# A fused adaptive layer, router and expert FFN on one core: memsets between the sends of the tail, logits turned by identity, and a layer cut into quarters

## The chip, the cores and the metric

The kernel runs on one core of one Trainium2 chip. The metric is the device time of one execution in microseconds (us). Three timed runs of the kernel before took 1132.72, 1134.52 and 1136.23 us; the median, 1134.52 us, is the time before. A separate, profiled execution took 1131.16 us, of which 1129.3 us lie between its first and last instruction (the span). All rows below come from that execution.

A core has five engines that run side by side, each through its own list in order: TensorE (PE; PEld is its weight load), VectorE (DVE), ScalarE (ACT), GpSimd (POOL) and SyncE (SP). They wait for one another by semaphores. Here SP issues the plain transfers and POOL the indirect ones, whose row addresses come from a tile of indices.

## The reference, cut to what matters

```python
y = gelu(x @ W.T + fc_bias + b + lowrank(x, u, v))       # 16 x 512 tokens of 512 numbers
prob = softmax(y @ w_router + b_router)                  # 16 experts
mask = the 4 largest of prob, per token
h = relu(y @ w1[e].T + b1[e])                            # expert e: 512 -> 128
out = x + sum over the 4 chosen e of (h @ w2[e]) + b2    # 128 -> 512
```

A token's output needs only its four experts, so the kernel sorts tokens by expert and multiplies tiles of tokens that share one expert.

## The kernel before, in words

**Stages.** The 8192 tokens are 64 *slots* of 128, four slots to a *batch*. The program counts slots `s` from 0 to 102, and every engine walks the same count, each doing its part of each slot.

- *Layer* (`s` below 64): PE multiplies the slot (12 products for the matrix, split into high and low parts, and one for the low-rank term and the bias), ACT applies gelu into a row buffer, PE turns the rows (`turn_batch`), and every second slot `router` makes logits. Per batch, `turn_logits` brings the logits to one token per partition, DVE does softmax and top 4 (`choose`, `choose_rest`), PE ranks the tokens of each expert (`ranks`) and DVE computes four row addresses per token (`place`).
- *Scatter*: POOL writes each slot's 128 rows four times into `xg`, a list per expert in device memory: `place_rows`, four indirect transfers per slot, at `s` = slot + 7.
- *Tiles*: 72 tiles; 49 hold 512 rows of one expert, the others two halves of 256. Tile `j` is worked on at `s = j + 30` (`LAG`). SP loads it from `xg`; PE turns it in four chunks (`turn_tile`), ACT and DVE split each chunk into a high and a low part (`take_tile`), PE does the first product (`ffn1`, 12 multiplications of 512 columns) into the one bank `hid`, ACT and DVE make the hidden layer, and in the next slot PE does the second product (`ffn2`, three multiplications a chunk). ACT copies result chunks 0 and 2, DVE 1 and 3.
- *Send*: POOL scatters the result chunks of tile `j` into `yt`, four indirect transfers, at `s = j + 32` (`send`).
- *Final sum*: when every send has landed, SP loads the four parts of each token from `yt`, DVE adds them to `x` and `b2`, and SP stores the output.

So slots 0 to 30 have the layer alone (and the first loads), slots 31 to 63 layer and tile together, slots 64 to 102 tiles alone.

**Order on POOL.** POOL's list is written out by slot: the four transfers of `place_rows`, then the four of `send` (the other way round in each batch's last slot). Behind each transfer stands a memset. `rest` clears 320 numbers a partition (80 from slot 71 on) and waits only for the memset before it. `stop`, from `PACED` on (slot 77, tile 45), clears 4 numbers and then waits for that same memset; it stands once in a tile, behind the second chunk.

```python
                if j + LAG + 2 < PACED:
                    rest(j + LAG + 2)
                elif c == 1:
                    stop()
```

**Buffers that couple the engines.** Results go to up to six buffers (`result_buffers`): 0 and 1, 2 (`yspare`, which lies on the upper half of `w2l`) up to tile `SPARE`, 3 from tile 36, 4 from 39 and 5 from 43, the last two until 54. ACT and DVE fill a buffer when its earlier sends have landed. The rests of slots up to 70 clear a part of `w2l` (expert 15's place). From tile 46 on the second product reads weights split ahead of time (`presplit_w2`); DVE writes their low parts into `w2l` in the order `PRESPLIT`, in slots 67 to 72 and 75 to 76, and for expert 15 first waits for all rests up to slot 70.

**Layer slots with tiles.** On PE a slot from 31 to 63 reads: layer (13 multiplications), router or not, `turn_batch` of the slot before, `ffn1`, and then four times `turn_tile` and `ffn2`. ACT does gelu and the copy of the turned batch first, then the hidden layer and the chunks. `lowrank_in` (the 8 multiplications of the low-rank term, into `hid`) stands at the start of a batch's first slot.

Of the kernel before, what the change touches and what calls it, by code (L numbers as in the profile page):

```python
# [5 lines left out]
P = 128  # L6
NB = 16
NTOK = 512
D = 512
NE = 16  # L10
# [20 lines left out]
PRE = 46  # L31
SPARE = 40
MORE = 36, 39, 43, 55
# [3 lines left out]
REST = 320  # L37
PACED = SLOTS + 13
PRESPLIT = [*range(8), *range(12, NE), *range(8, 12)]

# [134 lines left out]
def adaln_ffn(nc, xT, xrow, fvT, fuT, cond, fc, wT, wrT, br, w1T, b1T, w2T, b2R, outT):  # L175
    with ExitStack() as ctx:
# [3 lines left out]
        def sem(name):  # L180
# [32 lines left out]
        wrz = sb("wrz", [P, KC, 2 * NE], F32)  # L213
        sumk = sb("sumk", [P, NE], F32)
        lmax = sb("lmax", [P, 4], F32)
# [81 lines left out]
        s_gr = [sem(f"s_gr_{n}") for n in range(2)]  # L297
        g_z, g_id, g_up, g_tok, g_k, g_s, g_pace = (
            sem(n) for n in ("g_z", "g_id", "g_up", "g_tok", "g_k", "g_s", "g_pace"))
        p_z, p_w, p_r, p_lt, p_rk, p_cnt, p_pos, p_tn, p_f1, p_y = (  # L300
# [13 lines left out]
        def _(sp):  # L314
# [89 lines left out]
            for s in range(LAG + NTILE):  # L404
                b, q = divmod(s, 4)
                j = s - LAG
                if s + 6 < SLOTS:
                    load_x(s + 6)
                if q == 2 and b + 1 < NB:
                    load_u(b + 1)  # L410
                if q == 2 and b + 2 < NB:
                    load_v(b + 2)
                if 2 <= s < 2 + NE:
                    sp.dma_start(w1f[:, s - 2, :], w1T[s - 2]).then_inc(s_ws, 16)
                    sp.dma_start(w2f[:, s - 2, :], w2T[s - 2]).then_inc(s_ws, 16)
                if LAG <= s < LAG + 3 * NE and (s - LAG) % 3 == 0:
                    e = (s - LAG) // 3
                    sp.dma_start(xg[e * LREG:e * LREG + HALF, :],
                                 xrow.rearrange("r d -> (r d)")[0:HALF * W].rearrange("(r d) -> r d", d=W)
                                 ).then_inc(s_pad, 16)  # L420
                if j in (-4, -2):
                    load_tile(j // 2 + 2)
                if 2 <= j + 2 < NTILE:
                    load_tile(j + 2)
                if q == 1 and 2 <= b <= NB + 1:
                    store_tiles(b - 2)
                if s == SLOTS + 16:
                    sp.wait_ge(p_tn, TURN_BATCH[SLOTS - 1] + 1)
                    sp.wait_ge(v_ix, NB)
                    sp.wait_ge(v_p2, NE)  # L430
                    sp.wait_ge(v_w2, PRE)
                    sp.wait_ge(p_lt, NB)
                    sp.wait_ge(v_u, NB)
                    sp.dma_start(b2f[:, :], b2R).then_inc(s_b2, 16)
                if s == SLOTS + 16 + 8:
                    for n in (4, 5):
                        sp.wait_ge(s_y[n], results_sent(max(i for i in range(NTILE) if result_buffer(i) == n)))
                if SLOTS + 16 <= s < SLOTS + 16 + EARLY:
                    load_sum(s - SLOTS - 16)
# [42 lines left out]
        def _(pool):  # L482
# [31 lines left out]
            pool.iota(order[:, :], [[1, 2]], base=0, channel_multiplier=2).then_inc(g_k, 1)  # L514
            pool.memset(sumk[:, :], 0.0).then_inc(g_s, 1)
            for k in range(KC):
                pool.wait_ge(g_s, k + 1)
                pool.affine_select(out=sumk[:, :], in_=sumk[:, :], compare_op=ALU.not_equal, fill=1.0, base=-2 * NE * k,
                                   pattern=[[-1, NE]], channel_multiplier=1).then_inc(g_s, 1)

            paced = [0]

            def rest(s):

                if paced[0] > 0:
                    pool.wait_ge(g_pace, paced[0])
                idle = w2l[:, NE - 1, 0:REST].bitcast(F32) if s < SLOTS + 7 else rep[:, :, :].rearrange("p q e -> p (q e)")
                pool.memset(idle, 0.0).then_inc(g_pace, 1)  # L528
                paced[0] += 1
# [19 lines left out]
            def place_halves():  # L549
                pool.wait_ge(v_tb, NB + 1)  # L550
                pool.wait_ge(s_tb, 16 * NB)
                for h in range(2):
                    pool.indirect_dma_start(out=table.rearrange("r (h f) -> (r h) f", h=2),
                                            out_offset=bass.IndirectOffsetOnAxis(ap=thalf[:, h:h + 1], axis=0),
                                            in_=hval[:, h, :], in_offset=None).then_inc(s_th, 16)

            def send(j, c):
# [9 lines left out]
                if j + LAG + 2 < PACED:  # L567
                    rest(j + LAG + 2)
                elif c == 1:
                    stop()  # L570
# [16 lines left out]
        def _(act):  # L587
# [130 lines left out]
            for s in range(LAG + NTILE + 1):  # L718
# [18 lines left out]
                if s == KC:  # L737
                    take_batch(s - 1)
                if s < SLOTS:
                    gelu(s)  # L740
                if s == 1:
                    act.wait_ge(s_br, 48)
                if 1 <= s <= SLOTS and s != KC:
                    take_batch(s - 1)
                if j == NTILE - 1:
                    result(j - 1, 0)
                if 0 <= j < NTILE:
                    hidden(j, expert[j])
                if j == NTILE - 1:
                    split_hidden(j)  # L750
# [3 lines left out]
                for c in range(4):  # L754
# [6 lines left out]
                    if s > SLOTS and 0 <= j - 1 and j != NTILE - 1 and c in (2, 3) and 2 * c - 4 < chunks(j - 1):  # L761
                        result(j - 1, 2 * c - 4)
                if q == 3 and b + 1 < NB:
                    split_u(b + 1)
# [4 lines left out]
        def _(dve):  # L769
# [77 lines left out]
            def choose(b):  # L847
                lgs = rps[:, 256:256 + 4 * NE].rearrange("p (q e) -> p q e", q=4)
                dve.wait_ge(p_lt, b + 1)
                step(dve.tensor_reduce(lmax[:, :], lgs, AX.X, ALU.max))  # L850
                dve.tensor_tensor(lsub[:, :, :], lgs, lmax[:, :].unsqueeze(2).broadcast_to([P, 4, NE]),
                                  ALU.subtract).then_inc(v_sub, 1)
# [136 lines left out]
            def presplit_w2(n):  # L989
# [4 lines left out]
                if e == NE - 1:  # L994
                    dve.wait_ge(g_pace, 4 * SLOTS + 4 * (SLOTS + 5 - LAG))
                if e == 8:
# [162 lines left out]
        def _(pe):  # L1159
# [15 lines left out]

            def layer(s):
                b, q = divmod(s, 4)
                cols = slice(q * P, (q + 1) * P)
                if s >= 2:
                    pe.wait_ge(a_gel, s - 1)  # L1180
                for k in range(KC):
                    if s == 0:
                        pe.wait_ge(v_wl, k + 1)
                    for a, h in ((HI, HI), (HI, LO), (LO, HI)):
                        pe.matmul(lay[s % 2][:, :], xs[:, b % 2, k, h, cols], wls[:, k, a, :],  # L1185
                                  start=(k == 0 and a == HI and h == HI), stop=False)
                pe.wait_ge(v_u, b + 1)
                pe.wait_ge(v_z, b + 1)
# [36 lines left out]
            def turn_logits(b):  # L1225

                pe.wait_ge(v_lg, b + 1)
                pe.wait_ge(g_s, KC + 1)
                for q in range(4):
                    last = pe.matmul(rps[:, 256 + q * NE:256 + (q + 1) * NE], lgT[:, q * P:(q + 1) * P], sumk[:, :],  # L1230
                                     start=True, stop=True)
                last.then_inc(p_lt, 1)
# [102 lines left out]
            for s in range(LAG + NTILE + 1):  # L1335
                b, q = divmod(s, 4)
                j = s - LAG
                if s < SLOTS:
                    if q == 0:
# [70 lines left out]
```

## Time and profile before

| | |
|---|---|
| profiled execution, its span | 1131.16 us, 1129.3 us |
| runs | 1132.72, 1134.52, 1136.23 us |
| busy PE, DVE, ACT, POOL | 855.0, 857.7, 575.6, 729.1 us |
| POOL in 192 to 600 us | 364.93 us of 408 |
| PE in 192 to 600 us | 395.19 us of 408 |
| PE in 760 to 905 us | 142.07 us of 145 |
| DMA engines in 973 to 1129 us | 0.99 busy, 420 GB/s |

A busy share is an average over stages that have different limits. The time of POOL's next transfer starts is what tells most on POOL: the gap between a transfer and the next holds the memset and the wait, and a row's bracket names what ended an engine's idle time. "issue" there means that the engine waited for nothing that the profile shows.

### The profile page before, as it was taken

To read this page: it belongs to the slowest core of one execution; us is meant where nothing else is said; L and a number is where in the kernel's file an instruction comes from. 1 tells how busy PE (TensorE), PEld (TensorE's weight loads), DVE (VectorE), ACT (ScalarE), POOL (GpSimd) and SP (SyncE) were. 2 spreads that over 40 slices of the span, in tenths; PEclk is the share of its full clock that TensorE was granted. 3 is DMA by queue.
4 is the path that set the end of the run, shared out by engine and by line. 5 is a ranking of instruction groups with operands and counts; after the bars stand their busy time and mean duration, and the time that the engine had idled before them with its cause. 6 is when DMAs were issued, how large, how long until landed. Compare 5 with 4: busy or idle time off the path is not lost.

```text
span 1129.3 us, 18685 instructions
## 1 busy us (share of the span) xinstructions
PE 855.0 (76%) x4893; PEld 678.7 (60%) x4893; DVE 857.7 (76%) x2175; ACT 575.6 (51%) x1061; POOL 729.1 (65%) x1038
## 2 busy tenths in 40 slices
PE   8999977999899999999999877999999920000000
PEld 6777755877677787777777655788888810000000
DVE  4567656787677877777579975878999759977777
ACT  5555544766566775756477764766766700000000
POOL 1588888889888888888889898755556530000000
PEclk9999998999899999999999997999999965555555
DMA  5698668988898898889778877999987599999998
GB/s 190 236 358 302 245 244 340 304 309 291 289 303 302 300 300 309 289 291 321 270 270 313 312 279 257 343 320 344 319 291 251 196 345 417 430 425 432 429 429 375
DMA packets 103241, 354.88 MB, mean 314 GB/s; under 512 B 29961, under 2 KB 29961, under 8 KB 92384
## 3 DMA queue, kind: packets, MB, share of 16 engines
q1 hardware_dynamic: 59616, 217.22, 55.3%
q0 software_dynamic: 43424, 136.37, 30.6%
q8 instruction: 41, 0.67, 0.2%
q14 instruction: 64, 0.52, 0.1%
q10 hardware_dynamic: 96, 0.10, 0.0%
HBM read 200.47 MB, written 169.65 MB: 328 GB/s over the span
## 4 chain that ended last, share of the span: by engine, by line
PE 42%; POOL 22%; DMA 16%; DVE 10%; issue 6%; ACT 3%; ACTq 1%; SPq 0%; POOLq 0%; DVEq 0%
DMA w2l<-yt 9%; POOL xg L544 9%; PE hid L1294 8%; PE lay L1185 8%; POOL yt L563 7%; PE yps L1327 7%; POOL w2l L528 6%; PE trn L1279 5%; PE hid L1299 4%; DVE stx L1040 3%; DMA tabi<-table 2%; DMA xg<-grow,ix 2%; DMA outT<-ys 2%; PE hid L1171 1%; PE trn L1206 1%
## 5 line engine op out<-in xcount | busy, mean ns | idle before, releaser
L544 POOL DMA_INDIRECT xg<-grow,ix x224 | 224.9, 1004 | 71.0 <-issue 36.0
L817 DVE TENSOR_TENSOR gsb<-trn,gsb 128x512 fp32r<-128x512 f32 x239 | 160.8, 686 | 106.2 <-ACT gsb L643 104.1
L563 POOL DMA_INDIRECT yt<-ys,ids x170 | 179.0, 1053 | 62.5 <-issue 28.3
L1185 PE MATMUL lay<-w2l,xs 128*128 128x512 f32 x768 | 190.0, 396 | 0.0
L1279 PE MATMUL trn<-idf,gr 128*128 128x128 f32 x956 | 148.8, 280 | 24.4 <-ACT stx L635 11.3
L528 POOL MEMSET w2l<- 128x320 f32 x412 | 161.5, 392 | 0.1
L1185 PEld LDWEIGHTS lay<-w2l,xs 128*128 128x128 f32 x768 | 141.7, 189 | 29.4 <-DVE w2l L788 0.2
L1279 PEld LDWEIGHTS trn<-idf,gr 128*128 128x128 f32 x956 | 117.6, 143 | 64.3 <-DVE gsb L817 17.4
L643 ACT ACTIVATE gsb<-trn 128x512 fp32r<-128x512 f32 x239 | 142.9, 598 | 20.6 <-PE trn L1279 19.9
L1294 PE MATMUL hid<-gsb,w1c 128*128 128x512 f32 (+1 forms) x576 | 130.7, 369 | 2.2 <-DVE w1c L985 1.5
L671 ACT ACTIVATE hv<-hid,b1c 128x512 f32<-128x512 f32 (+1 forms) x94 | 52.7, 585 | 140.6 <-PE hid L1299 130.4
L1327 PE MATMUL yps<-w2c,hh 128*128 128x512 f32 x330 | 120.0, 445 | 2.5 <-DVE hl L1008 2.1
L1294 PEld LDWEIGHTS hid<-gsb,w1c 128*128 128x128 f32 x576 | 93.3, 189 | 28.5 <-ACT gsb L643 14.7
L626 ACT ACTIVATE grow<-lay 128x512 f32<-128x512 f32 x56 | 33.5, 598 | 100.7 <-DMA xg<-grow,ix 55.9
L1299 PE MATMUL hid<-gsb,w1c 128*128 128x512 f32 (+1 forms) x288 | 68.6, 361 | 12.0 <-DVE gsb L817 12.0
L1327 PE MATMUL yps<-w2c,hl 128*128 128x512 f32 x165 | 66.4, 402 | 0.0
L1299 PEld LDWEIGHTS hid<-gsb,w1c 128*128 128x128 f32 x288 | 49.9, 191 | 20.6 <-DVE gsb L817 12.4
L563 POOL DMA_INDIRECT yt<-yspare,ids x52 | 54.1, 1041 | 8.5 <-issue 8.2
L563 POOL DMA_INDIRECT yt<-stx,ids x40 | 43.9, 1097 | 24.1 <-ACT stx L702 6.7
L795 DVE TENSOR_TENSOR xs<-stx,xs 128x512 fp32r<-128x512 f32 x64 | 44.0, 691 | 16.2 <-ACT xs L599 15.6
L1327 PEld LDWEIGHTS yps<-w2c,hh 128*128 128x128 f32 x330 | 51.2, 196 | 4.4 <-DVE hl L1008 2.8
L985 DVE TENSOR_TENSOR w1c<-w1f,w1c 128x512 fp32r<-128x512 f32 x72 | 49.6, 689 | 3.0 <-issue 1.4
(243 smaller groups left out, 1809.6 us busy)
## 6 DMA issues: line engine op xcount, KB each, us to landing
gr<-xg SPq DMA_DIRECT2D x49, 1056.0 KB
xs<-yt SPq DMA_DIRECT2D x16, 2048.0 KB, 19.5
w2l<-yt SPq DMA_DIRECT2D x15, 2048.0 KB, 19.5
gr<-xg SPq DMA_DIRECT2D x45, 528.0 KB
stx<-xT SPq DMA_DIRECT2D x64, 256.0 KB, 4.1
outT<-ys SPq DMA_DIRECT2D x31, 512.0 KB, 20.4
xg<-xrow SPq DMA_DIRECT2D x16, 528.0 KB
w2f<-xrow SPq DMA_DIRECT2D x16, 512.0 KB, 12.4
```

The source lines that it names most:

```text
L528: pool.memset(idle, 0.0).then_inc(g_pace, 1)
L544: pool.indirect_dma_start(out=xg, out_offset=bass.IndirectOffsetOnAxis(ap=ix[:, row_buffer(b), q, k:k + 1], axis=0), in_=grows[row_buffer( ...
L563: pool.indirect_dma_start(out=yt, out_offset=bass.IndirectOffsetOnAxis(ap=ids[:, j % 8, c:c + 1], axis=0), in_=yss[result_buffer(j)][:, c, ...
L643: act.activation(gsb[:, :, HI, c * P:(c + 1) * P], turned[TURN_BANK[n]][:, :].rearrange("p (k t) -> p k t", k=KC), ACT.Copy).then_inc(a_tn, 1)
L671: act.activation(hv[:, h * n:(h + 1) * n], hid[:, h * n:(h + 1) * n], ACT.Relu, bias=b1c[:, bass.DynSlice(e[h], 1)]).then_inc(a_hv, 1)
L817: dve.tensor_tensor(gsb[:, :, LO, c * P:(c + 1) * P], turned[TURN_BANK[n]][:, :].rearrange("p (k t) -> p k t", k=KC), gsb[:, :, HI, c * P: ...
L985: dve.tensor_tensor(w1x[h][:, LO, :], w1f[:, bass.DynSlice(e, 1), :].rearrange("p a d -> p (a d)"), w1x[h][:, HI, :].bitcast(F32), ALU.sub ...
L1185: pe.matmul(lay[s % 2][:, :], xs[:, b % 2, k, h, cols], wls[:, k, a, :], start=(k == 0 and a == HI and h == HI), stop=False)
L1279: last = pe.transpose(turned[TURN_BANK[n]][:, k * P:(k + 1) * P], gr[:, j % 2, c, k * P:(k + 1) * P], idf[:, :])
L1294: pe.matmul(hid[:, cols], w1x[h][:, a, k * P:(k + 1) * P], gsb[:, k, HI, cols], start=(h == 0 and k == 0 and a == HI), stop=False)
L1299: last = pe.matmul(hid[:, cols], w1x[h][:, HI, k * P:(k + 1) * P], gsb[:, k, LO, cols], start=False, stop=(h == len(parts) - 1 and k == KC ...
L1327: last = pe.matmul(second_out[RESULT_BANK[n]][:, :], hx[:, c * P:(c + 1) * P], w[a], start=(i == 0), stop=(i == 2))
```

## The change

1. POOL, tail: a memset with a wait (`stop`) stands behind every send from tile 46 on, not behind one in four from tile 45 on. The rests from slot 69 on clear 320 numbers of `fu` (before: 80 of `rep`, from slot 71 on), and the two transfers of `place_halves` get a rest each. SP waits for these rests before it loads `b2` into `fu`, one slot later than before.
2. Buffer 2 is used up to tile 38, not 40. `PRESPLIT` puts expert 15 last, and its wait covers rests up to slot 68. By this rule the last tile in buffer 2 is 35, and expert 8, which waits for it, comes in slot 72.
3. `turn_logits` turns all 128 rows by the identity, and a new sum on DVE in `choose` adds the four parts (before: four small products with `sumk`, which did both).
4. In slots 31 to 63 PE does a quarter of the layer first, and one quarter behind each of the first three chunks; `turn_batch` moves behind `ffn1` (except in a batch's first slot), `lowrank_in` to the end of the slot before. On ACT gelu moves to the slot's end.

```diff
-SPARE = 40
+SPARE = 38
-PACED = SLOTS + 13
-PRESPLIT = [*range(8), *range(12, NE), *range(8, 12)]
+PACED = SLOTS + 14
+DUMP = SLOTS + 5
+PRESPLIT = [*range(8), *range(12, NE - 1), *range(8, 12), NE - 1]
...
-                if s == SLOTS + 16:
+                if s == SLOTS + 17:
+                    sp.wait_ge(g_pace, 4 * SLOTS + 4 * (PACED - LAG - 2) + 2)
...
-                idle = w2l[:, NE - 1, 0:REST].bitcast(F32) if s < SLOTS + 7 else rep[:, :, :].rearrange("p q e -> p (q e)")
+                if s == DUMP:
+                    pool.wait_ge(p_lt, NB)
+                idle = w2l[:, NE - 1, 0:REST].bitcast(F32) if s < DUMP else fu[:, 0:REST]
...
+                    rest(4 * (NB + 1) + 4)
...
-                elif c == 1:
+                else:
                     stop()
...
+                spread = LAG < s < SLOTS
+                if s < SLOTS and not spread:
                     gelu(s)
...
+                if spread:
+                    gelu(s)
...
-                    dve.wait_ge(g_pace, 4 * SLOTS + 4 * (SLOTS + 5 - LAG))
+                    dve.wait_ge(g_pace, 4 * (DUMP - 7) + 4 * (DUMP - LAG - 2))
...
-                    last = pe.matmul(rps[:, 256 + q * NE:256 + (q + 1) * NE], lgT[:, q * P:(q + 1) * P], sumk[:, :],
-                                     start=True, stop=True)
+                    last = pe.transpose(rps[:, q * P:(q + 1) * P], lgT[:, q * P:(q + 1) * P], idf[:, :])
...
+                if LAG < s < SLOTS:
+                    if q == 0:
+                        turn_batch(s - 1)
+                    layer(s, 0, 1)
+                    if q % 2 == 1:
+                        router(s - 2)
+                    ffn1(j)
+                    if q > 0:
+                        turn_batch(s - 1)
...
+                    for c in range(4):
+                        turn_tile(j + 1, c)
+                        ffn2(j - 1, c)
+                        if c < KC - 1:
+                            layer(s, c + 1, c + 2)
+                    if q == 3 and b + 1 < NB:
+                        lowrank_in(b + 1)
```

POOL's list at the start of the stops, before: the sends (`yt`) of tiles 44 (the last two, from `ys`), 45 (`grow`) and 46 (`stx`), with the memsets between them.

```order
L563 DMA yt<-ys,ids 32768x512
L528 MEMSET rep 128x80
L563 DMA yt<-ys,ids 32768x512
L528 MEMSET rep 128x80
L563 DMA yt<-grow,ids 32768x512 x2
L533 MEMSET pace 128x4
L563 DMA yt<-grow,ids 32768x512 x2
L563 DMA yt<-stx,ids 32768x512 x2
L533 MEMSET pace 128x4
```

The same place of POOL's list now: the last sends of tile 45 (from `stx`) and those of tile 46 (`ys`).

```order
L562 DMA yt<-stx,ids 32768x512
L526 MEMSET fu 128x320
L562 DMA yt<-stx,ids 32768x512
L526 MEMSET fu 128x320
L562 DMA yt<-ys,ids 32768x512
L531 MEMSET pace 128x4
L562 DMA yt<-ys,ids 32768x512
L531 MEMSET pace 128x4
L562 DMA yt<-ys,ids 32768x512
L531 MEMSET pace 128x4
```

No send of the tail follows another directly any more: 102 sends (25 tiles of four and one of two) have a stop behind them, where 27 of 106 had one.

PE's list in a first slot of a batch with layer and tile, before: `lowrank_in` (into `hid`), the layer (`lay`), `turn_batch` (from `grow`), `ffn1` (`hid`), and the first two chunks (`trn`, `yps`).

```order
L1171 MATMUL hid<-xs,w2l 96x512 x8
L1185 MATMUL lay<-w2l,xs 128x512 x12
L1190 MATMUL lay<-w2l 128x512
L1206 MATMUL trn<-idf,grow 128x128 x4
L1294 MATMUL hid<-gsb,w1c 128x512 x8
L1299 MATMUL hid<-gsb,w1c 128x512 x4
L1279 MATMUL trn<-idf,gr 128x128 x4
L1327 MATMUL yps<-w2c,hh 128x512 x2
L1327 MATMUL yps<-w2c,hl 128x512
L1279 MATMUL trn<-idf,gr 128x128 x4
```

The same slot now (`lowrank_in` is the last of the slot before).

```order
L1177 MATMUL hid<-xs,w2l 96x512 x8
L1215 MATMUL trn<-idf,grow 128x128 x4
L1192 MATMUL lay<-w2l,xs 128x512 x3
L1301 MATMUL hid<-gsb,w1c 128x512 x8
L1306 MATMUL hid<-gsb,w1c 128x512 x4
L1286 MATMUL trn<-idf,gr 128x128 x4
L1334 MATMUL yps<-w2c,hh 128x512 x2
L1334 MATMUL yps<-w2c,hl 128x512
L1192 MATMUL lay<-w2l,xs 128x512 x3
L1286 MATMUL trn<-idf,gr 128x128 x4
```

Nine of the layer's twelve multiplications left the place between `lowrank_in` and `ffn1`, and three of them stand between a chunk and the next.

## Rows read from the trace of the kernel before

**Rows 1.** Page, 40 slices of the span: busy tenths of POOL.
```profile
POOL 1588888889888888888889898755556530000000
```
**Rows 2.** POOL's waits from 50 to 700 us: us in total, times, longest.
```profile
POOL xg L544 <- issue: 40.2, 245, 0.2
POOL yt L563 <- issue: 26.3, 159, 0.3
```
**Rows 3.** Timeline of POOL: start us, us, instruction; first scatter, first send of slot 71.
```profile
40.24 1.32 POOL L544 DMA_INDIRECT xg<-grow,ix  x1 [34.33 <-DVE ix L891]
...
684.35 0.99 POOL L563 DMA_INDIRECT yt<-grow,ids  x1 [0.16 <-issue]
```
**Rows 4.** Page, costliest groups: the rests up to slot 70 (count, busy us, mean ns).
```profile
L528 POOL MEMSET w2l<- 128x320 f32 x412 | 161.5, 392 | 0.1
```
**Rows 5.** Chain of waits, in order of time (start us, us): layers of two successive batches.
```profile
344.69 2.73 PE lay L1185 x12
...
392.69 2.73 PE lay L1185 x12
```
**Rows 6.** Timeline of PE and DVE at a batch's first slot.
```profile
342.68 2.01 PE L1171 MATMUL hid<-xs,w2l 128*96 128x512 f32 x8
345.75 0.68 DVE L811 SCALAR_TENSOR_TENSOR w2l<-hid,w2l 32x512 fp32r<-32x512 f32 x1
347.85 2.09 PE L1294 MATMUL hid<-gsb,w1c 128*128 128x512 f32 x8
```
**Rows 7.** Waits of DVE and of PE, 600 to 700 us.
```profile
DVE w2l L998 <- POOL w2l L528: 13.0, 1, 13.0
PE hid L1299 <- DVE gsb L817: 12.0, 1, 12.0
```
**Rows 8.** Timeline of POOL: sends of tiles 45 and 46 with their stops.
```profile
720.83 0.99 POOL L563 DMA_INDIRECT yt<-grow,ids  x1 [0.30 <-issue]
721.78 0.15 POOL L533 MEMSET pace<- 128x4 f32 x1
722.90 0.99 POOL L563 DMA_INDIRECT yt<-grow,ids  x1 [0.98 <-POOL pace L533]
724.19 0.99 POOL L563 DMA_INDIRECT yt<-grow,ids  x1 [0.30 <-issue]
...
726.97 1.28 POOL L563 DMA_INDIRECT yt<-stx,ids  x1 [0.49 <-DVE stx L1024]
...
729.34 0.98 POOL L563 DMA_INDIRECT yt<-stx,ids  x1 [0.98 <-POOL pace L533]
```
**Rows 9.** Timeline of DVE beside the send at 726.97.
```profile
726.71 0.68 DVE L1008 TENSOR_TENSOR hl<-hv,hh 128x512 fp32r<-128x512 f32 x1
```
**Rows 10.** All that waited for the 27 stops: us in total, times.
```profile
  POOL yt L563: 24.6, 26
```
**Rows 11.** POOL's largest group from 720 to 918 us (count, busy us, mean ns, idle before).
```profile
L563 POOL DMA_INDIRECT yt<-ys,ids x58 | 63.1, 1088 | 44.1 <-ACT ys L702 13.8 <-DVE ys L1024 11.8 <-issue 10.5
```
**Rows 12.** Chain of waits: `ffn1` of tiles 49 and 70.
```profile
732.59 2.18 PE hid L1294 x16
...
895.06 2.17 PE hid L1294 x16
```
**Rows 13.** Timeline of POOL at the end; the chain's last send and its landing.
```profile
909.51 0.99 POOL L563 DMA_INDIRECT yt<-stx,ids  x1 [0.30 <-ACT stx L702]
911.39 0.98 POOL L563 DMA_INDIRECT yt<-stx,ids  x1 [0.78 <-POOL pace L533]
915.26 2.66 DMA yt<-ys,ids
```
**Rows 14.** Groups over the run: the logits' products, and a DVE pass over one PSUM bank.
```profile
L1230 PE MATMUL rps<-sumk,fu 128*128 128x16 f32 x128 | 16.0, 257 | 1.5 <-DVE fu L845 1.4
L845 DVE TENSOR_SCALAR fu<-rps,brc 128x512 f32<-128x512 f32 x16 | 12.0, 749 | 9.2 <-PE rps L1221 9.2
```
**Rows 15.** Busy time by engine in the final sum; the last three are PEclk, DMA share, GB/s.
```profile
973.00:1129.00 156.00, 0.00 (x0) 0.00 (x0) 121.89 (x104) 0.00 (x0) 0.00 (x0) 0.50 0.99 420
```

More of the change, by code:

```diff
@@ L213, in adaln_ffn @@
         wrz = sb("wrz", [P, KC, 2 * NE], F32)
-        sumk = sb("sumk", [P, NE], F32)
         lmax = sb("lmax", [P, 4], F32)
@@ L297, in adaln_ffn @@
         s_gr = [sem(f"s_gr_{n}") for n in range(2)]
-        g_z, g_id, g_up, g_tok, g_k, g_s, g_pace = (
-            sem(n) for n in ("g_z", "g_id", "g_up", "g_tok", "g_k", "g_s", "g_pace"))
+        g_z, g_id, g_up, g_tok, g_k, g_pace = (
+            sem(n) for n in ("g_z", "g_id", "g_up", "g_tok", "g_k", "g_pace"))
         p_z, p_w, p_r, p_lt, p_rk, p_cnt, p_pos, p_tn, p_f1, p_y = (
@@ L514, in _ @@
             pool.iota(order[:, :], [[1, 2]], base=0, channel_multiplier=2).then_inc(g_k, 1)
[L515 to L519, printed above, removed]
             paced = [0]
@@ L738, in _ @@
                     take_batch(s - 1)
-                if s < SLOTS:
+                spread = LAG < s < SLOTS
+                if s < SLOTS and not spread:
                     gelu(s)
@@ L742, in _ @@
                     act.wait_ge(s_br, 48)
-                if 1 <= s <= SLOTS and s != KC:
+                if 1 <= s <= SLOTS and s != KC and not (spread and q > 0):
                     take_batch(s - 1)
@@ L748, in _ @@
                     hidden(j, expert[j])
+                if spread and q > 0:
+                    take_batch(s - 1)
                 if j == NTILE - 1:
@@ L847, in choose @@
             def choose(b):
-                lgs = rps[:, 256:256 + 4 * NE].rearrange("p (q e) -> p q e", q=4)
+                lgs = lexp
                 dve.wait_ge(p_lt, b + 1)
-                step(dve.tensor_reduce(lmax[:, :], lgs, AX.X, ALU.max))
-                dve.tensor_tensor(lsub[:, :, :], lgs, lmax[:, :].unsqueeze(2).broadcast_to([P, 4, NE]),
+                step(dve.tensor_reduce(lgs[:, :, :], rps[:, :].rearrange("p (q k e) -> p q e k", q=4, k=KC)[:, :, 0:NE, :],
+                                       AX.X, ALU.add))
+                step(dve.tensor_reduce(lmax[:, :], lgs[:, :, :], AX.X, ALU.max))
+                dve.tensor_tensor(lsub[:, :, :], lgs[:, :, :], lmax[:, :].unsqueeze(2).broadcast_to([P, 4, NE]),
                                   ALU.subtract).then_inc(v_sub, 1)
@@ L1174, in lowrank_in, with layer @@
                 last.then_inc(p_z, 1)
-            def layer(s):
+            def layer(s, k0=0, k1=KC):
                 b, q = divmod(s, 4)
                 cols = slice(q * P, (q + 1) * P)
-                if s >= 2:
+                if s >= 2 and k0 == 0:
                     pe.wait_ge(a_gel, s - 1)
-                for k in range(KC):
+                for k in range(k0, k1):
                     if s == 0:
@@ L1186, in layer @@
                                   start=(k == 0 and a == HI and h == HI), stop=False)
+                if k1 < KC:
+                    return
                 pe.wait_ge(v_u, b + 1)
@@ L1227, in turn_logits @@
                 pe.wait_ge(v_lg, b + 1)
-                pe.wait_ge(g_s, KC + 1)
                 for q in range(4):
-                    last = pe.matmul(rps[:, 256 + q * NE:256 + (q + 1) * NE], lgT[:, q * P:(q + 1) * P], sumk[:, :],
-                                     start=True, stop=True)
+                    last = pe.transpose(rps[:, q * P:(q + 1) * P], lgT[:, q * P:(q + 1) * P], idf[:, :])
                 last.then_inc(p_lt, 1)
@@ L1337, in _ @@
                 j = s - LAG
+                if LAG < s < SLOTS:
[7 more added lines that the diff above has]
+                        turn_batch(s - 1)
+                    if q == 3:
+                        counts(b - 1)
+                    for c in range(4):
[5 more added lines that the diff above has]
+                        lowrank_in(b + 1)
+                    if q == 1:
+                        turn_logits(b - 1)
+                    if q == 2:
+                        ranks(b - 1)
+                    continue
                 if s < SLOTS:
```

## The prediction

> **What bounds the kernel now.** I read the 40 slices first, then POOL's waits, then its timeline, then the chain of waits at the end. In the slices POOL stands at 8 or 9 tenths from the third slice to the 25th [rows 1]; a reader might take that for an engine with a tenth to spare. The list of its waits says otherwise: from 50 to 700 us it waited for nothing but "issue", 66.5 us in 404 gaps of about 0.16 us, one before each transfer [rows 2]. So POOL never had to wait for data, and its own list is the bound of that stretch. From its first scatter at 40.24 us to the first send of slot 71 at 684.35 us [rows 3] it ran 412 transfers with 412 rests [rows 4], (684.35 - 40.24) / 412 = 1.563 us each. A slot with layer and tile holds eight, 12.5 us; four slots hold 50.0 us.
>
> PE looks busier there, but it is the follower. One batch of layers starts 48.0 us after the one before where it runs unhindered [rows 5], 2.0 us less than POOL needs, and the difference comes back as waits for row buffers.
>
> After 684 us POOL has less to do and catches up; then PE sets the pace: 21 tiles from 732.59 to 895.06 us, 7.74 us each [rows 12]. The last send starts at 915.26 and has landed 2.66 us later [rows 13], and nothing of the final sum can start before. From 917.9 to the span's end at 1129.3 are 211.4 us, in which the DMA engines are 0.99 busy [rows 15]; that block moves as a whole.
>
> **Part 1, the stop behind every send.** Without anything between them two sends start 1.29 us apart (722.90 to 724.19); with a stop between them 2.07 us (720.83 to 722.90), though the second one's result had long been ready: POOL was a tile behind, and the row names the memset `pace` as what ended the wait [rows 8]. All 26 sends behind a stop paid, 24.6 us, 0.95 us each [rows 10]. Before, a tile needs three starts at 1.29 and one at 2.07, 5.9 us, and PE's 7.74 hides it. Now it needs four at 2.07 or more, 8.3 us, and nothing hides that: POOL is the bound again, to the end.
>
> What one send costs: clean 2.07. With DVE beside it, more: the send at 726.97, with a DVE subtraction of two SBUF operands started at 726.71 [rows 9], took 1.28 us, not 0.99, and the next start came 2.37 later [rows 8]. From means it is 1.088 us for the send [rows 11], 0.15 for the memset, which starts 0.04 before the send's end [rows 8], and 0.95 for the wait: 2.15. The least that a row shows is 1.88, from 909.51 to 911.39 [rows 13]; the most 2.37. I take 2.12, between clean and mean, because the sends now fall anywhere in DVE's round and not always next to that subtraction.
>
> The Trainium skill, SBUF — State Buffer, section "Who interferes with whom", says that DVE and GpSimd share one read and one write port under an exclusive lock, and that a DVE instruction with two SBUF inputs gets in the way of a GpSimd instruction that reads SBUF. The row at 726.97 agrees; the group's mean of 1.088 us, nearer to 0.99 than to 1.28, says that most sends meet none. If every send met one, each would start 2.37 after the last; that case is among the rivals.
>
> The sum on POOL: up to slot 70 nothing is added, 684.35. Then come 28 sends of tiles 39 to 45 and the two transfers of `place_halves`, each now with a full rest: 30 x 1.563 = 46.9, so tile 46 starts at 731.2. Before it started at 725.5, by the shorter rests. Then 102 sends: the last starts 101 x 2.12 = 214.1 later, at 945.4, and lands at 948.0. That is 30.1 us after 917.9. PE cannot hide it: it runs at 7.74 a tile and waits for free result buffers.
>
> **Part 2, the order of the low parts.** DVE waited 13.0 us for the rests of slot 70 before it overwrote expert 15's place, and PE 12.0 us behind it [rows 7]. Now that wait asks for slot 68 and comes last, and expert 8's asks for tile 35, sent in slot 67: both are over by then. What is late next: result 42 reuses tile 38's buffer, sent in slot 70, and tile 45 can't be loaded before slot 70's rows have landed. PE gains 5 to 7 us at most and spends them waiting for POOL. Worth 0 while POOL is the bound, and 7 at most if it weren't.
>
> **Part 3, the logits.** Eight recorded products of 0.257 us a batch [rows 14] become four turns; the new DVE sum reads the same bank as the 0.749 us pass [rows 14], of which it reads half: 0.3 to 0.75 us a batch. POOL uses what comes of it a slot later, and never waited for it after the first batch [rows 2]. From -0.5 to +0.7 us in the first batch, where POOL does wait for the row addresses; I take 0.
>
> **Part 4, the layer in quarters.** The same multiplications in another order. Two costs: ACT's gelu moves to the slot's end, behind the chunks, so its wait for row buffers hits later, which gives PE slack; and the low-rank term loses cover. Before, `hid` was read from the term's start at 342.68 until DVE had it at 346.43, and `ffn1` came at 347.85, behind a whole layer [rows 6]. Now `turn_batch` and three multiplications stand there: nine multiplications of 0.23 us (2.73 / 12 [rows 5]) fewer, 2.05 us, against 1.42 us of slack: 0.6 us late in a batch's first slot, twice that if ACT and DVE are behind. PE then needs 48.0 + 0.6 to 1.2 us per batch, still below POOL's 50.0. Worth 0; the cover is 2.0 us per batch, and what exceeds it would be paid 8 times.
>
> **The sum.** 1131.16, the profiled execution's own time, plus 30.1 is 1161.3. The median of the runs shown lies 3.4 above that execution; on it the same 30.1 gives 1164.6. I forecast 1164.
>
> **Rivals.**
> *The stop is covered (not slower).* If POOL found its wait for the memset over by the time a result is ready, the tail would stay with PE, and part 2 could show: 1134.5 less 0 to 7, say 1130. The place is the gap between two sends in slots 78 to 102, and the price per send decides: 7.74 / 4 = 1.93 us keeps pace with PE, and to make up the 5.7 us later start over 25 tiles it needs 1.88. For it: one row shows 1.88, and a stop in a waiting POOL overlaps the wait. Against: 2.07 in a POOL that was behind, and 26 waits of 0.95 on average. At 1.93 the last send would start at 926.1 and the time still be 1145.
> *Starvation.* If the new order on PE loses more than the 2.0 us per batch, POOL waits for results in slots 31 to 63. At 1 us more in each of 33 slots, less 8 x 2.0 us of cover, 17 us come on top: 1181. For it: `ffn1` now follows low-rank closely, and gelu stands before the hidden layer's split on ACT. Against: every other distance between a turn and the product that needs it has grown.
> *The longest send.* All 101 at 2.37, as if each met a subtraction on DVE: 239.4 us, 25 more than forecast, 1189. For it: the row at 726.97. Against: the clean one at 720.83, and the mean.
> *The change doesn't do what it says.* PE's reorder may shorten nothing visible because POOL has no slack there; that is already in the forecast.
>
> **How the numbers follow.** The main case, POOL bound to the end with 1.98 to 2.27 us a send, gives 1150 to 1180 and has 0.80. The covered stop has 0.07 (0.05 faster, 0.02 the same), starvation 0.05, the longest send 0.03, and a stop near PE's pace, 1140 to 1150, 0.05. A measurement of this kernel can't tell less than 0.3%, 3.4 us, from no change. Faster 0.05, the same 0.03, slower 0.92. The range runs from 1147 to 1182: the main case with a margin for the starting point of tile 46, and it leaves out the covered stop and the longest sends.
>
> **What would show it.** Right: POOL's sends from tile 46 on start 2.05 to 2.2 us apart with the wait ended by `pace`, 8.2 to 8.8 us a tile; the last one lands near 948; PE has gaps before `ffn2` or `ffn1` in the tail; POOL's waits up to 700 us still show "issue" alone; the 13.0 us wait of DVE is gone; the final sum still takes some 211 us. Wrong: sends that wait for ACT and DVE in the tail as before (the stop is covered); POOL waiting for `a_y` or `v_y` before 684 us (starvation); slot 71's first send far from 684.

## The result, and the profile after

The kernel after took 1159.37 us (median of nine runs, 1153.58 to 1164.75); the kernel before 1133.62 us beside it (ten runs, 1130.04 to 1136.43). The ratio is 1.0229 [1.0204, 1.0254]: slower, by 25.8 us between the medians, where 30.1 were forecast. The profiled execution took 1162.35 us with a span of 1160.6, 31.2 more than the one before. It lies 3 us above its median and the one before some 2.5 below its own, so the rows below, which come from these two executions, differ by 31.2 us where the medians differ by 25.8.

The last send had landed at 948.73 us; the prediction had worked out 948.0. That agreement is luck: two misses cancel, and the rows show both. First POOL, up to the stops. The slices stand beside [rows 1], PE's with them:

```profile
PE   8999968999999898999999889999999800000000
POOL 0588888888888888887878888755565530000000
```

The list of POOL's waits from 50 to 700 us (total, times, longest) answers to [rows 2], where "issue" stood alone:

```profile
POOL xg L542 <- issue: 39.8, 242, 0.2
POOL yt L562 <- issue: 24.5, 145, 0.7
POOL xg L542 <- DVE ix L897: 7.1, 6, 1.8
POOL yt L562 <- DVE ys L1030: 4.7, 7, 1.3
POOL yt L562 <- DMA tabi<-table: 1.2, 3, 0.9
```

POOL now waits 13.0 us in 16 gaps for row addresses (`ix`), results (`ys`) and tables, where "issue" alone would have cost some 2.5 (16 x 0.16). Its timeline (start, duration, instruction, wait and what ended it) shows what that adds up to; the first and the third row answer to [rows 3]:

```profile
41.77 1.32 POOL L542 DMA_INDIRECT xg<-grow,ix  x1 [38.06 <-DVE ix L897]
...
542.00 0.98 POOL L562 DMA_INDIRECT yt<-ys,ids  x1 [1.33 <-DVE ys L1030]
...
697.11 0.99 POOL L562 DMA_INDIRECT yt<-grow,ids  x1 [0.16 <-issue]
...
743.89 0.99 POOL L562 DMA_INDIRECT yt<-ys,ids  x1 [0.16 <-issue]
744.86 0.13 POOL L531 MEMSET pace<- 128x4 f32 x1
745.77 0.98 POOL L562 DMA_INDIRECT yt<-ys,ids  x1 [0.78 <-POOL pace L531]
...
747.85 1.48 POOL L562 DMA_INDIRECT yt<-ys,ids  x1 [0.98 <-POOL pace L531]
...
946.65 0.98 POOL L562 DMA_INDIRECT yt<-ys,ids  x1 [0.78 <-POOL pace L531]
```

Slot 71 begins at 697.11, not at 684.35: 12.8 us late, of which 1.5 stand in the first scatter already. From there to tile 46 it takes 46.8 us (worked out: 46.9). Then 101 starts take 946.65 - 743.89 = 202.8 us, 2.008 each, 11.3 us less than the 214.1 forecast. POOL's waits from 684 us on, which answer to [rows 10], name the stop as the bound of the tail:

```profile
POOL yt L562 <- POOL pace L531: 63.9, 79, 1.0
POOL yt L562 <- issue: 15.8, 41, 1.1
POOL yt L562 <- DVE ys L1030: 3.3, 5, 0.8
```

The chain ends its sends with a landing of 2.08 us [rows 13], and the final sum runs from 948.73 to 1160.6, 211.9 us, with the DMA engines again 0.99 busy [rows 15].

What made slot 71 late is on PE. Its longest waits from 192 to 697 us are one that the kernel before did not show and the small one that was forecast for the low-rank term:

```profile
PE rps L1230 <- DVE lsub L883: 21.4, 8, 2.7
PE hid L1301 <- DVE w2l L815: 4.8, 7, 0.7
```

`L1230` is the router. It writes into `rps` and waits until DVE has read the ranks there (`lsub` is the tile that `place` calls `slot`). PE's timeline in one such slot; the pass on DVE that ends the wait is there from 546.82 to 547.04:

```profile
543.57 0.94 PE L1192 MATMUL lay<-w2l,xs 128*128 128x512 f32 x3
547.18 0.96 PE L1230 MATMUL rps<-stx,wrz 128*32 128x256 f32 x8 [2.68 <-DVE lsub L883]
548.07 3.34 PE L1301 MATMUL hid<-gsb,w1c 128*128 128x512 f32 x8
```

One quarter of the layer, three multiplications, stands ahead of the router; before it was the whole layer. So PE is there 2.7 us too early, once per batch. It pays a second time: busy time by engine around the wait (PE, PEld, DVE, ACT, POOL, then the granted clock, DMA share and GB/s) shows the clock behind the pause at the lower of its two levels, 1.2 of 2.4 GHz, for most of two stretches (their means are 0.55 and 0.61, from 548.0 to 550.5 us it is 0.50).

```profile
543.40:547.20 3.80, 1.12 (x13) 0.68 (x13) 2.46 (x6) 3.53 (x6) 2.73 (x4) 1.00 1.01 359
547.20:549.00 1.80, 1.80 (x10) 0.97 (x11) 1.66 (x11) 0.00 (x0) 0.28 (x1) 0.55 0.80 271
549.00:551.30 2.30, 2.30 (x8) 1.74 (x8) 1.24 (x9) 0.00 (x0) 2.14 (x3) 0.61 0.87 349
551.30:553.00 1.70, 1.70 (x12) 1.29 (x11) 0.01 (x1) 0.52 (x1) 1.53 (x4) 1.00 0.91 361
```

The eight multiplications behind the pause took 3.34 us; at full clock they take 2.09 [rows 6]. Five of the eight pauses were followed by such a stretch; in the five those multiplications took 3.34 to 3.78 us. Two successive starts of the low-rank term show a batch of 52.5 us on PE (the seven batches from 193 to 560 us have a mean of 52.4), and POOL's list needs 50.0:

```profile
507.24 2.01 PE L1177 MATMUL hid<-xs,w2l 128*96 128x512 f32 x8
...
559.70 2.01 PE L1177 MATMUL hid<-xs,w2l 128*96 128x512 f32 x8
```

### The profile page after: what moved, and what is told of

The parts are those of the page before. It is cut to its first block, busy times and chain, and to the rows that moved or that the text cites. A ratio compares the mean times of both kernels' runs of the same rounds, so it can differ in the third digit from the quotient of the medians.

```text
span 1160.6 us, 18712 instructions
## 1 busy us (share of the span) xinstructions
PE 855.5 (74%) x4829; PEld 679.6 (59%) x4829; DVE 864.6 (75%) x2191; ACT 580.5 (50%) x1061; POOL 740.8 (64%) x1114
## 4 chain that ended last, share of the span: by engine, by line
PE 46%; POOL 16%; DMA 13%; DVE 11%; issue 9%; ACT 2%; SPq 2%; ACTq 0%; POOLq 0%; DVEq 0%
PE lay L1192 10%; DMA w2l<-yt 9%; PE hid L1301 9%; PE yps L1334 9%; PE trn L1286 7%; POOL xg L542 6%; POOL yt L562 6%; PE hid L1306 4%; POOL w2l L526 3%; DVE stx L1046 3%; DMA outT<-ys 2%; PE trn L1215 2%; PE rps L1230 1%; SPq L373 1%; DVE ys L1053 1%
## 5 line engine op out<-in xcount | busy, mean ns | idle before, releaser
L1192 PE MATMUL lay<-w2l,xs 128*128 128x512 f32 x768 | 208.8, 400 | 0.0
L526 POOL MEMSET w2l<- 128x320 f32 x396 | 155.2, 392 | 0.1
L1301 PE MATMUL hid<-gsb,w1c 128*128 128x512 f32 (+1 forms) x576 | 137.6, 383 | 13.4 <-ACT gsb L642 5.6
L1301 PEld LDWEIGHTS hid<-gsb,w1c 128*128 128x128 f32 x576 | 99.4, 199 | 53.7 <-ACT gsb L642 20.3
L1334 PE MATMUL yps<-w2c,hh 128*128 128x512 f32 x330 | 116.6, 434 | 2.4 <-DVE hl L1014 2.1
L1306 PE MATMUL hid<-gsb,w1c 128*128 128x512 f32 (+1 forms) x288 | 69.0, 362 | 0.0
L1014 DVE TENSOR_TENSOR hl<-hv,hh 128x512 fp32r<-128x512 f32 x72 | 48.9, 679 | 10.1 <-ACT hh L678 9.8
L1306 PEld LDWEIGHTS hid<-gsb,w1c 128*128 128x128 f32 x288 | 50.6, 193 | 8.6
L562 POOL DMA_INDIRECT yt<-yspare,ids x48 | 50.1, 1043 | 7.9 <-issue 7.4
```

Source lines behind the costliest of these rows:

```text
L562: pool.indirect_dma_start(out=yt, out_offset=bass.IndirectOffsetOnAxis(ap=ids[:, j % 8, c:c + 1], axis=0), in_=yss[result_buffer(j)][:, c, ...
L1301: pe.matmul(hid[:, cols], w1x[h][:, a, k * P:(k + 1) * P], gsb[:, k, HI, cols], start=(h == 0 and k == 0 and a == HI), stop=False)
L1306: last = pe.matmul(hid[:, cols], w1x[h][:, HI, k * P:(k + 1) * P], gsb[:, k, LO, cols], start=False, stop=(h == len(parts) - 1 and k == KC ...
L1334: last = pe.matmul(second_out[RESULT_BANK[n]][:, :], hx[:, c * P:(c + 1) * P], w[a], start=(i == 0), stop=(i == 2))
```

## The experiments

Theory: the stops cost through their waits, and the quarters through the router's wait for `place` and the clock behind it. Rivals: the stop's memset is what costs; the quarters cost by the low-rank term or by ACT's later gelu; the turned logits make the first scatter late; the quarters would pay once their wait is gone. Every comparison is with the kernel before beside the same runs (1134.47, 1133.01 and 1132.94 us in the three groups of runs).

**e1, the stops alone**, in the kernel before.

```diff
-                elif c == 1:
+                else:
                     stop()
```

> The kernel before, with a stop behind every send from tile 45 on and nothing else. Theory (the stops bind POOL): its first stop follows the send at about 719.5 us; 105 starts at the 2.01 us that the changed kernel shows put the last send at 930.6, landed at 933, 15 us later than before: 1148 to 1150. Rival (a stop is covered by the wait for results, and the loss comes from the layer's quarters): the tail stays at PE's 7.7 us a tile, 1133.

Measured: 1147.95 us, 1.0124 [1.0091, 1.0157], 13.5 us. POOL's waits in the tail:

```profile
POOL yt L563 <- POOL pace L533: 62.7, 78, 1.0
```

As expected. The last send starts at 933.11 and lands at 935.2, 17.3 us behind 917.9; its profiled execution lies as far above that of before.

**e2, the rest alone**: the kernel after with one stop in four.

```diff
-                else:
+                elif c == 1:
                     stop()
```

> The changed kernel, with one stop per tile again (behind the second chunk, from tile 46 on). Theory: POOL needs 5.9 us a tile and follows PE, whose first product of tile 49 came 8.6 us later than before (741.2 against 732.6); the end moves by that, 1141 to 1143, some 17 us less than the changed kernel. Rival (quarters alone): no difference, 1159.

Measured: 1139.82 us, 1.0047 [1.0022, 1.0072], one to three us under what was expected. The router's 21.4 us are still there. So the stops are worth 1159.4 - 1139.8 = 19.6 us in the kernel after, against 13.5 in the kernel before. The parts do not add up because a tail with PE as its bound [rows 12] makes up part of a late start, while a tail with POOL as its bound hands all of it on; that reason is argued from the two sums, and no run separates it.

**e3, no quarters**: the kernel after with the old order on PE and ACT.

```diff
-                spread = LAG < s < SLOTS
+                spread = False
...
-                if LAG < s < SLOTS:
+                if False:
                     if q == 0:
```

> The changed kernel with the old order in slots 31 to 63 (layer in one piece, gelu and the batch's turn where they were). Theory: POOL no longer starves there (10.9 us of waits go), keeps the 1.5 us later start, the longer rests and all stops: tile 46 at 732.7, last send landed at about 938, 1152 to 1155. Rival (quarters alone): 1134. Second rival (the quarters gave something too that is lost now): above 1159.

Measured: 1149.34 us, 1.0139 [1.0109, 1.0169], 10.0 us less than after, 3 us better than expected. POOL's waits up to 700 us:

```profile
POOL xg L542 <- issue: 39.9, 242, 0.2
POOL yt L562 <- issue: 25.5, 155, 0.2
POOL yt L562 <- DVE ys L1030: 0.7, 4, 0.2
```

Its timeline, first send of slot 71:

```profile
684.12 0.99 POOL L562 DMA_INDIRECT yt<-grow,ids  x1 [0.17 <-issue]
```

The starvation is gone and slot 71 is back where it was before the change. The late start in the tail came from the quarters alone.

**e4, memset without its wait**: each stop waits for the memset of the stop before.

```diff
+                pool.wait_ge(g_pace, paced[0])
                 pool.memset(pace[:, :], 0.0).then_inc(g_pace, 1)
                 paced[0] += 1
-                pool.wait_ge(g_pace, paced[0])
```

> The changed kernel with the small memset behind every send, but waiting for the memset before it and not for itself. Theory (the wait costs, not the memset): starts 1.3 us apart where POOL is behind, 5.2 us a tile, so POOL follows PE: 1141 to 1143 as with one stop. Rival (each extra instruction on POOL costs, or spacing the sends does): 1150 to 1159.

Measured: 1142.03 us, 1.0078 [1.0055, 1.0100], as expected. All 102 memsets are still there, and 17 of the stops' 19.6 us are gone. In the tail POOL waits for data again:

```profile
POOL yt L562 <- ACT ys L701: 23.6, 12, 4.4
POOL yt L562 <- issue: 16.8, 93, 0.2
```

The price is the wait behind the memset, and the memset's own time is hidden.

**e5, the small logit products**, in the kernel after: `sumk` and its product are put back and DVE's sum goes.

```diff
-                    last = pe.transpose(rps[:, q * P:(q + 1) * P], lgT[:, q * P:(q + 1) * P], idf[:, :])
+                    last = pe.matmul(rps[:, 256 + q * NE:256 + (q + 1) * NE], lgT[:, q * P:(q + 1) * P], sumk[:, :],
+                                     start=True, stop=True)
```

> The changed kernel with the logits as before (four small products with sumk, no sum on DVE). Theory (the new sum delays the row addresses): the first scatter starts 1.5 us earlier (40.2 against 41.8), POOL's waits for row addresses of 1.8 us at a batch's first scatter shrink by about 0.5 each; 1154 to 1158. Rival (that part costs nothing): 1159.

Measured: 1163.64 us, 1.0274 [1.0230, 1.0318]: a miss. It was to be faster than after and was 4.3 us slower by the medians, though the two intervals overlap. Two starts of the low-rank term:

```profile
456.96 2.01 PE L1182 MATMUL hid<-xs,w2l 128*96 128x512 f32 x8
...
509.93 2.01 PE L1182 MATMUL hid<-xs,w2l 128*96 128x512 f32 x8
```

A batch takes 52.97 us here and 52.46 in the kernel after. That difference can't be put down to the products alone: in this run the eight multiplications behind each of the router's eight pauses took 2.94 to 3.78 us, in the kernel after behind five of eight, and no run separates the two. What the turns are worth on PE is read better where no such pause stands: 48.0 us a batch in e7, 47.5 in e9, both below. The late first scatter, which the expectation had put on part 3, was no effect of it: that scatter starts between 38.8 and 40.7 us in the runs with small products and between 38.5 and 41.8 in those with turned ones.

**e6, the router later**: behind `ffn1`, the quarters kept.

```diff
                     layer(s, 0, 1)
+                    ffn1(j)
                     if q % 2 == 1:
                         router(s - 2)
-                    ffn1(j)
```

> The changed kernel with the router of every second slot behind ffn1 instead of ahead of it. Theory (in the quartered slots the router waits up to 2.7 us for place, a batch on PE then takes 52 to 54 us where POOL needs 50, and POOL starves by 10.9 us): the waits of the router go, POOL's waits up to 700 us shrink below 3 us, and with all stops still there the time falls by 8 to 11 us, 1148 to 1152. Rival (the starvation comes from gelu at the slot's end, or from the row addresses): 1157 to 1160.

Measured: 1150.64 us, 1.0164 [1.0118, 1.0209], as expected, 8.7 us less than after. PE's clock is at 1.00 from 192 to 600 us. PE's waits from 192 to 697 us:

```profile
PE hid L1301 <- ACT gsb L642: 7.0, 1, 7.0
...
PE hid L1301 <- DVE w2l L815: 4.9, 7, 0.7
```

In POOL's list of waits "issue" stands alone again (the rest are at most 0.2 us each). Its timeline, first send of slot 71:

```profile
685.43 0.99 POOL L562 DMA_INDIRECT yt<-grow,ids  x1 [0.17 <-issue]
```

The move of this one call takes the router's wait and POOL's starvation away, while the low-rank term's 0.7 us stay and the gelu is as late as in the kernel after. Five of seven batches take PE 49.0 to 49.3 us, less than POOL's 50.0. So the router's wait, with the clock behind it, is the cause, and the other two are not.

**e7, half the rest**: the kernel before, to see whether POOL's list binds.

```diff
-REST = 320
+REST = 160
```

> The kernel before with rests of 160 numbers instead of 320. Theory (POOL's list binds from 40 to 684 us): a transfer with its rest takes 1.44 us instead of 1.56, up to PE's own 48 us a batch in slots 31 to 63; 12 us go before slot 30 and 16 after: 1104 to 1112. Rival (the DMA engines, 0.86 busy there, or PE bind): 1130 to 1134, with transfers on POOL that get longer by what the rests lose.

Measured: 1089.60 us, 0.9620 [0.9580, 0.9661], 43 us faster, more than the 21 to 29 expected. Busy time by engine from 192 to 600 us, PE first:

```profile
192.00:600.00 408.00, 407.11 (x2273) 321.19 (x2272) 315.54 (x978) 279.83 (x504) 344.94 (x550) 1.00 0.89 311
```

The chain, two starts of the low-rank term:

```profile
420.30 1.85 PE hid L1171 x8
468.30 1.85 PE hid L1171 x8
```

PE is busy without a gap and takes 48.0 us a batch, the figure read in [rows 5]; POOL now waits for ACT's results. Eight batches of 2.0 us give 16. Two more things went that the expectation had not priced in full: the scatters of slots 0 to 30 are done earlier (one batch's low-rank term at 179.25 us, at 190.28 before), and DVE's 13.0 us wait for the rests [rows 7] is 0.6. 11 + 16 + 12.4 = 39.4; the last send starts 41.2 earlier, at 874.08. This sum is argued from rows: no run takes its terms apart, and while POOL binds, taking the 13.0 us wait away gave nothing (e12).

**e8, all of it mended**: the kernel after with the edits of e2, e5, e6 and e7; quarters and the order of the low parts stay.

```diff
-REST = 320
+REST = 160
...
-                else:
+                elif c == 1:
                     stop()
...
+                    ffn1(j)
                     if q % 2 == 1:
                         router(s - 2)
-                    ffn1(j)
```

> The changed kernel with small logits, the router behind ffn1, one stop per tile and rests of 160 numbers: what remains of the change is the layer in quarters, buffer 2 up to tile 38 and the new order of the low parts. Theory: POOL at 1.44 us a transfer, PE at 48 us a batch or a little above, no wait of 13 us for the rests, tail at PE's pace: 1098 to 1108, 3 to 7 us below the kernel before with the same rests. Rival (the quarters themselves cost): above that kernel.

Measured: 1106.44 us, 0.9775 [0.9732, 0.9819]. As a time it falls in the expected range; but against e7, which it was to beat, it is 16.8 us slower. The rival was right: the quarters cost even without the router's wait. PE in the first slot of a batch, and the next start:

```profile
331.54 2.01 PE L1182 MATMUL hid<-xs,w2l 128*96 128x512 f32 x8
335.38 2.08 PE L1308 MATMUL hid<-gsb,w1c 128*128 128x512 f32 x8 [0.69 <-DVE w2l L822]
...
380.89 2.01 PE L1182 MATMUL hid<-xs,w2l 128*96 128x512 f32 x8
```

A batch takes 49.35 us, 1.35 more than e7's, 0.69 of it the wait for the low-rank term. Over eight batches that is 10.8 of the 16.8 us; 4.1 more stand ahead of the first of them, whose low-rank term starts at 183.39 us and in e7 at 179.25. What those 4.1 are, and the rest, stays open. The change's second part, which this run keeps, is not the cause: e9 below has it too, without quarters, and takes 1089.57 us.

**e9 to e11, no quarters, short rests, turned logits**: the kernel after with one stop in four, the old order on PE and ACT (the edits of e2 and e3), and rests of 160, 80 and 16 numbers.

```diff
-REST = 320
+REST = 160   # e9; 80 in e10, 16 in e11
```

> The changed kernel with the layer in one piece again, one stop per tile and rests of 160 numbers; kept are the turned logits, buffer 2 up to tile 38 and the order of the low parts. Theory (with short rests PE binds, 48.0 us a batch, and the turned logits take 0.4 us a batch off PE): 3 to 5 us below the kernel before with rests of 160 (1089.6): 1084 to 1087. Rival (turned logits only delay the row addresses): 1089 to 1092.

> The same with rests of 80 numbers. Theory (PE binds already with 160): within 4 us of the run with 160, at most what slots before 30 still give. Rival (POOL still binds): 412 x 0.06 us, 25 us less. Second rival (spacing the scatters is needed for the other transfers): slower than with 160.

> The same with rests of 16 numbers, nearly none. Theory (PE binds): as with 80, within 4 us. Rival (crowded transfers delay loads, PE waits for tiles): 5 us or more above the run with 160.

Measured: 1089.57 us, 0.9605 [0.9578, 0.9632]; 1085.92, 0.9585 [0.9560, 0.9611]; 1087.56, 0.9603 [0.9579, 0.9627]. e9 was to be some 3 to 5 us below e7 and is not: PE's batch is shorter (47.5 to 47.8 us in six of seven, against 48.0), and nothing of it is left at the end. In 660 to 860 us PE was busy for 195.09 us of 200 there, 197.56 in e7; where the gain is given back is open. The rests' length makes no difference between 160 and 16, as expected: PE binds, and no run shows that transfers closer together got in each other's way. e10 has the lowest time, 47 us under the kernel before beside it and 73 under the kernel after.

**e12, the order of the low parts alone**, with the longer rests of the tail, in the kernel before.

```diff
-SPARE = 40
+SPARE = 38
...
-PACED = SLOTS + 13
-PRESPLIT = [*range(8), *range(12, NE), *range(8, 12)]
+PACED = SLOTS + 14
+DUMP = SLOTS + 5
+PRESPLIT = [*range(8), *range(12, NE - 1), *range(8, 12), NE - 1]
...
```

> The kernel before with the change's second part alone: buffer 2 up to tile 38, the order of the low parts, and the longer rests of slots 69 to 77 that go with it; logits, layer and one stop per tile as before, rests of 320. Theory (the 13.0 us wait of DVE goes, but the next limits, result 42's buffer and tile 45's rows, let PE gain 5 to 7 us at most): 1127 to 1131. Rival (worth nothing, since POOL binds up to slot 70 and its rests behind it are longer): 1133 to 1136.

Measured: 1132.52 us, 0.9987 [0.9967, 1.0007]: it was worth nothing, as the rival said. The longest wait of PE from 600 to 720 us, where [rows 7] had 12.0 behind DVE's 13.0:

```profile
PE hid L1308 <- ACT gsb L649: 8.4, 1, 8.4
```

DVE's wait is gone and another took its place: ACT, behind `ffn1`'s chunks, was held 8.3 us by result buffers whose sends had not landed.

## Why the prediction was near, and where it was wrong

The sign, the size and the end of the sends came out as forecast, but not for all the reasons given, and the size by luck. Of the signs that the prediction listed, two that it called wrong came (POOL waited for `v_y` before 684 us, and slot 71 began 12.8 us late), and a tile of the tail took 8.0 us, not 8.2 to 8.8. Step by step:

- **POOL's list binds** (first part). Right: with shorter rests the kernel before is 43 us faster and PE takes over at the 48.0 us a batch that was read for it (e7).
- **Part 1, mechanism and place.** Right: sends from tile 46 on are paced by `pace` (79 of 101 waits), the price is the wait and not the memset (e1, e4), and tile 46 starts 46.8 us after slot 71's first send.
- **Part 1, the price of a send.** Too high, by 0.11 us, 11.3 over 101. The send itself has 1.057 us where 1.088 was taken [rows 11]. The larger part is "0.95 for the wait", a mean of 26 waits that all stood in one place: the kernel before has its one stop per tile ahead of the tile's third send. There the kernel after waits as long, 0.96 us on the mean of 25 (twelve of 0.97 or 0.98, seven of 1.07, six of 0.78). Ahead of a tile's other three sends, where the kernel before had no stop, 73 of 76 waits are 0.78 or 0.79 us, and the mean of all 101 is 0.83. The four sends of one tile:

```profile
767.73 0.98 POOL L562 DMA_INDIRECT yt<-grow,ids  x1 [0.78 <-POOL pace L531]
...
769.61 0.98 POOL L562 DMA_INDIRECT yt<-grow,ids  x1 [0.78 <-POOL pace L531]
...
771.69 0.99 POOL L562 DMA_INDIRECT yt<-grow,ids  x1 [0.98 <-POOL pace L531]
...
773.58 0.98 POOL L562 DMA_INDIRECT yt<-grow,ids  x1 [0.79 <-POOL pace L531]
```

  The stops of e1, in the kernel before, split in the same way: 0.95 ahead of the third send, 0.78 to 0.79 ahead of the others. So the 1.88 from start to start that one row showed [rows 13] was the common case (62 of 101 starts come within 1.90), not the least. Why the third place is dearer was not found.
- **Part 2, worth 0.** Right (e12), with the price of the next wait, 8.4 us, now measured.
- **Part 3, worth 0.** Not refuted: no run shows an effect of it on the time that is clear of noise. On PE the turned logits take 0.5 us less a batch (e7, e9), 4 in eight. In the kernel after, where PE binds, they may give that back, but the 4.3 us of e5 hold the clock as well and lie within overlapping intervals.
- **Part 4, "Worth 0".** The step that failed. The low-rank term's wait was right in place and near in size (0.7 us a batch, 0.6 to 1.2 forecast), though ten multiplications had left that place and not nine, which makes the 0.6 some 0.85 (10 x 0.2275 - 1.42). A batch of 48.6 to 49.2 us on PE was near as well: without the router's wait it is 49.0 to 49.3 (e6). What failed is the sentence that ruled out the starvation rival: "every other distance between a turn and the product that needs it has grown". It looked at distances on PE alone. The router's distance to DVE's `place` had shrunk from thirteen multiplications to three, and the wait is written in the router's own first lines. It cost 21.4 us of PE in eight batches and lower clock behind five of them, against 8 x 2.0 us of cover; slot 71 came 12.8 us late, and in e6 and e3 it comes 11.7 and 13.0 earlier than that.
- **The starvation rival** (0.05) thus happened, at about 12 us where 17 was worked out, and its cause was another than either of the two named for it. Without that miss, e3's kernel is what the prediction described, and it took 1149.3, 15 us under the forecast.
- **The longest send** (0.03). It didn't come: of the 102 sends in the tail, 81 took under 1.05 us. The Trainium skill, SBUF — State Buffer, section "Who interferes with whom", says that a DVE instruction with two SBUF inputs contends with a GpSimd instruction that reads SBUF. The trace agrees, and its rows show when: all 21 longer sends, up to 2.04 us, began while such a pass on DVE was under way with 0.2 us or more to go, and each ended 0.85 to 0.87 us behind that pass. The send at 747.85 above is one, beside this pass:

```profile
747.79 0.68 DVE L991 TENSOR_TENSOR w2c<-w1f,w2c 128x512 fp32r<-128x512 f32 x1
```

  Of the other 81 sends, 52 met such a pass too, but one that was nearly over, that started during the send or, once, only 0.02 us ahead of it; none was longer than 1.02 us. In the kernel before the split is the same: over its whole run 66 sends began well inside such a pass with over 0.2 us of it to go, and all 66 were longer; of the other 220 one was. So "most meet none" was a misreading: of the 106 sends in the tail of before 67 met such a pass, and 37 were longer.
- **The final sum.** Right: 211.9 us.

The forecast of 1164 is 4.6 us above the median. With both misses mended from the start, 684.35 + 46.8 + 101 x 2.008 + 2.08 + 12.8, the end of the sends is 948.8; the forecast was good as a number because -11.3 and +12.8 met, and that is luck.

## What to carry to other kernels

When a call moves to an earlier place, go through every wait in it and ask who produces that semaphore on another engine and how long after; a distance that is long on its own engine says nothing of that. A cover (here 2.0 us a batch) is spent once: add up all that is late before calling one of them free. And when an engine's list binds, what pads the list, here memsets behind transfers, is the first thing to shorten: halving it gave 43 us, more than any part of the change was forecast to give or cost. And a price holds for the place in the list where it was read: ahead of three sends in four the same stop cost 0.78 us, not 0.95.

## What the runs showed of the hardware

A wait of POOL for its own small memset took 0.78 or 0.79 us in 79 of 101 cases in the tail of after, 0.97 or 0.98 in 12 and 1.06 to 1.08 in 10; 19 of those 22 longer ones stand ahead of a tile's third send, and why was not found. PE's clock was granted at the 1.2 GHz level behind five of eight pauses of 2.7 us. From the router's start to the end of `ffn1` it was then 5.15 to 6.40 us, and 3.60 to 3.63 behind the other three; so such a pause cost 2.7 us or more than 4. An indirect send of POOL was longer only where it began in a two-input SBUF pass of DVE that had 0.2 us or more to go (21 of 102 in the tail of after; over its whole run 45 of the 49 that began well inside such a pass, and none of the other 237), and in the tail it then ended 0.85 to 0.87 us behind that pass. In the tail sends beside a pass that started later, or had less to go, took 0.98 to 1.02 us.
